# Attention and feed-forward stacks: split rotations, reordered work on all engines, a different norm guard and layer-norm gain operation

## The edit

VectorE: the two multiplications of a rotation, by cosine and by sine, become separate pieces, so that other work can stand between them; `denominators` is split from its reciprocal and moves to the head of the tile; the norm guard, a `tensor_scalar` maximum with 1e-24, becomes a reduction by maximum over pairs (sum, 1e-24), with the constants set once; layer norm's gain and offset changes from `tensor_scalar` to `scalar_tensor_tensor` and moves behind the subtraction of the maxima in tiles with `e == 0`; the reciprocal of the norms and the scaling of the queries move behind the subtraction of the maxima, and the reciprocal of the deviations moves ahead of them. TensorE: in `e == 0` the key product comes ahead of `spread_roots`. ScalarE: in `e == 0` the copy of the keys comes ahead of the squares, and the exponentials come before `gates`; in `e == 1` deviations, values and exponentials come before `output_out`. GpSimd: the carried keys come ahead of the tables, and the softmax weights ahead of both additions of the rotations. SyncE: the copies of the values wait for the attention product in both tiles.

```diff
+        self.n2 = sb("n2", [P, 2 * HEADS, 2])
...
+        self.nc.gpsimd.memset(self.n2[:, :, :], 1e-24)
...
                             load_x(0, e)
                     else:
                         load_x(p + 1, e)
-                    if e == 1 and S3[e]:
-                        sp.wait_ge(oT_sb, T - 1)
+                    if S3[e]:
+                        sp.wait_ge(o_mm, T - 1)
                     sp.dma_start(vB[WIN:P, e, :], vA[0:P - WIN, e, :]).then_inc(vB_dma, 16)
                     sp.dma_start(vB[0:WIN, e, :], vA[P - WIN:P, 1 - e, :]).then_inc(vB_dma, 16)
                 if isinstance(p, int) and L + 1 < DEPTH:
...
                 if S2:
                     query_transposes()
                 if e == 0:
+                    if S1:
+                        key_product()
                     if FP:
                         spread_roots()
-                    if S1:
-                        key_product()
                     if S2:
                         key_transposes()
                     if S4:
...
                 if S2:
                     queries_out()
-                if S1:
-                    query_squares()
-                if S2:
-                    keys_out()
-                if S1:
-                    key_squares()
-                if S3:
-                    weights_out()
                 if e == 0:
-                    if FS:
-                        centred_squares()
+                    if S2:
+                        keys_out()
                     if S1:
-                        norm_roots()
+                        query_squares()
+                        key_squares()
                     if S3:
-                        output_out()
-                    if S1:
-                        values_out()
-                    if FP:
-                        gates()
-                else:
+                        weights_out()
                     if S1:
                         norm_roots()
                         values_out()
                     if S3:
                         output_out()
+                    if S2:
+                        exponentials()
+                    if FP:
+                        gates()
+                    if FS:
+                        centred_squares()
+                else:
+                    if S1:
+                        query_squares()
+                    if S2:
+                        keys_out()
+                    if S1:
+                        key_squares()
+                    if S3:
+                        weights_out()
+                    if S1:
+                        norm_roots()
                     if FS:
                         deviations()
-                if S2:
-                    exponentials()
+                    if S1:
+                        values_out()
+                    if S2:
+                        exponentials()
+                    if S3:
+                        output_out()
             walk(act, pair)
...
                 for e in range(2):
                     tile_step(L, p, G, e, S1, S2[e], S3[e], S4[e], FS, FP)
-            def rotate(x, slot, T, e, done):
+            def turn_cos(x, slot, e):
                 src = ps[slot][:, :].rearrange("p (h d) -> p h d", d=DH)
                 cos = tab[:, e, 2 * x, :].rearrange("p (a d) -> p a d", a=1)
                 nc.vector.tensor_tensor(rot1[:, x, :].rearrange("p (h d) -> p h d", d=DH), src,
                                         cos.to_broadcast([P, HEADS, DH]), ALU.mult)
+
+            def turn_sin(x, slot, e, done):
+
                 half = DH // 2
                 swapped = ps[slot][:, :].rearrange("p (h a d) -> p h a d", a=2, d=half)[:, :, ::-1, :]
                 sin = tab[:, e, 2 * x + 1, :].rearrange("p (o a d) -> p o a d", o=1, a=2)
...
                 Lf, pf = back(L, p, 3)
                 pz = back(L, p, 2)[1]
-                def rotate_queries():
+                def queries_cos():
                     dve.wait_ge(q_mm, T + 1)
                     dve.wait_ge(tab_done, T + 1)
                     wait(dve, q_n, T)
-                    rotate(0, 3, T, e, q_rot)
+                    turn_cos(0, 3, e)
+
+                def queries_sin():
+                    turn_sin(0, 3, e, q_rot)
                 def normalise():
                     dve.wait_ge(xr_mm, G - 2)
                     nc.vector.tensor_tensor(xm[:, :], xc[:, :], ps[2][:, CH:CH + PAIR], ALU.mult).then_inc(xm_done, 1)
+
+                def gain():
                     dve.wait_ge(xm_done, G - 2)
                     wait(dve, hg_mm, G - 3)
-                    nc.vector.tensor_scalar(xn[:, :], xm[:, :], lng[:, Lf:Lf + 1], lnb[:, Lf:Lf + 1],
-                                            ALU.mult, ALU.add).then_inc(xn_done, 1)
+                    nc.vector.scalar_tensor_tensor(xn[:, :], xm[:, :], lng[:, Lf:Lf + 1],
+                                                   lnb[:, Lf:Lf + 1].to_broadcast([P, PAIR]), ALU.mult, ALU.add
+                                                   ).then_inc(xn_done, 1)
                 def gate():
                     dve.wait_ge(ha_mm, G - 2)
...
+                def inverse_denominators():
...
-                def rotate_keys():
+                def keys_cos():
...
-                    rotate(1, 1, T, e, k_rot)
+                    turn_cos(1, 1, e)
...
+                def keys_sin():
+                    turn_sin(1, 1, e, k_rot)
...
-                    nc.vector.tensor_reduce(n2[:, 0:HEADS], heads(sq[:, 0, :]), AX.X, ALU.add).then_inc(q_n2, 1)
+                    nc.vector.tensor_reduce(n2[:, 0:HEADS, 0], heads(sq[:, 0, :]), AX.X, ALU.add).then_inc(q_n2, 1)
...
-                    nc.vector.tensor_reduce(n2[:, HEADS:2 * HEADS], heads(sq[:, 1, :]), AX.X, ALU.add
+                    nc.vector.tensor_reduce(n2[:, HEADS:2 * HEADS, 0], heads(sq[:, 1, :]), AX.X, ALU.add
...
+                def guard_norms():
+                    dve.wait_ge(q_n2, T + 1)
...
-                    nc.vector.tensor_scalar(nx[:, :], n2[:, :], 1e-24, None, ALU.max).then_inc(n_max, 1)
+                    nc.vector.tensor_reduce(nx[:, :], n2[:, :, :], AX.X, ALU.max).then_inc(n_max, 1)
...
                                                               own(g.zb, h, pf * PAIR, PAIR), ALU.add, ALU.add)
                     last.then_inc(za_done, 1)
-                if S1:
-                    rotate_queries()
                 if e == 0:
+                    if S3:
+                        denominators()
+                        inverse_denominators()
+                    if S1:
+                        queries_cos()
+                        keys_cos()
                     if FP:
                         normalise()
-                    if S3:
-                        denominators()
                     if S1:
-                        rotate_keys()
+                        queries_sin()
+                        keys_sin()
                     if S4:
                         add_attention()
                     if S1:
                         norms()
                     if FS:
                         centre()
+                    if S1:
+                        guard_norms()
+                    if S2:
+                        maxima()
+                        subtract_maxima()
+                    if FP:
+                        gain()
+                    if S1:
+                        inverse_norms()
+                        scale_queries()
                 else:
+                    if S3:
+                        denominators()
+                    if S1:
+                        queries_cos()
                     if FP:
                         gate()
+                    if S1:
+                        queries_sin()
                     if S3:
-                        denominators()
+                        inverse_denominators()
                     if S4:
                         add_attention()
                     if S1:
-                        rotate_keys()
+                        keys_cos()
+                        keys_sin()
                         norms()
-                if S2:
-                    maxima()
-                if S1:
-                    inverse_norms()
-                if S2:
-                    subtract_maxima()
-                if S1:
-                    scale_queries()
-                if e == 1:
+                        guard_norms()
+                    if S2:
+                        maxima()
+                        subtract_maxima()
                     if FS:
                         inverse_deviations()
+                    if S1:
+                        inverse_norms()
+                        scale_queries()
                     if FP:
                         add_feed_forward()
...
-                if S1:
...
-                    if L == 0 and isinstance(p, int) and p == 2 and e == 0:
-                        pool.wait_ge(rope_in, 16)
-                    nc.gpsimd.tensor_tensor(
```

(17 more changed lines are left out.)

## The computation

```python
def attn_layer(x, Wqkv, qs, ksc, Wo):              # 16 heads of 64, windows of 32 tokens
    qkv = x @ Wqkv
    q, k, v = jnp.split(qkv, 3, -1)                # split by head with sh()
    q = l2norm(q) * qs                             # l2norm: t / maximum(norm(t), 1e-12)
    k = l2norm(k) * ksc
    q = q * cos * scale + rotate_half(q) * sin * scale
    k = k * cos * inv + rotate_half(k) * sin * inv
    out = local_attention(q, k, v)                 # own window and the one before, softmax
    return out.transpose(0, 2, 1, 3).reshape(b, n, INNER) @ Wo

def ffn_layer(x, g, bln, W1, b1, W2, b2):
    mu = x.mean(-1, keepdims=True)
    var = ((x - mu) ** 2).mean(-1, keepdims=True)
    xn = (x - mu) / jnp.sqrt(var + 1e-05) * g + bln
    a, gate = jnp.split(xn @ W1 + b1, 2, -1)
    return a * jax.nn.gelu(gate, approximate=False) @ W2 + b2

# a stack: for each of DEPTH = 6 layers
x = attn_layer(shift_tokens(x), ...) + x
x = ffn_layer(shift_tokens(x), ...) + x

# the program: x is (1, 2048, 128), float32
x = x + convolution(layernorm(x))
x = x + stack(layernorm(x))
x = x + causal_attention(layernorm(x))
x = x + stack(layernorm(x))
```

## Where the time went without the edit

| | before |
|---|---|
| median of 3 runs | 4350.95 us (4348.88 to 4365.84) |
| the profiled execution: its time, its span | 4350.86 us, 4349.1 us |
| mean granted TensorE clock | 0.971 |
| busy: TensorE matmul, its weight loads | 3911.3 us (90%), 2746.8 us (63%) |
| busy: VectorE, ScalarE, GpSimd | 3562.5 us (82%), 3124.5 us (72%), 2112.6 us (49%) |
| VectorE, `xn` (L857), layer-norm gain and offset, `tensor_scalar`, x96 | 198.3 us, mean 2065 ns |
| VectorE, `qn` (L925), scaling of queries, x192 | 395.0 us, mean 2057 ns |
| VectorE, norm guard (L899), `tensor_scalar`, x192 | 35.8 us, mean 186 ns |
| GpSimd, tables `tab` (L1011), x192 | 323.7 us, mean 1686 ns |
| GpSimd, scaled keys `kn` (L1038), x192 | 367.3 us, mean 1913 ns |

### Its profile

How to read it: one execution, slowest core, us unless ns; L and a number is a source line. 1 busy time by engine, 2 the same in 40 slices (tenths; PEclk the granted TensorE clock), 3 DMA queues, 4 the chain that set the end, 5 groups by cost and what they waited for, 6 DMA issues and landing times. The chain is left out here.

```text
span 4349.1 us, 104157 instructions
## 1 busy us (share of the span) xinstructions
PE 3911.3 (90%) x42696; PEld 2746.8 (63%) x42696; DVE 3562.5 (82%) x4401; ACT 3124.5 (72%) x4047; POOL 2112.6 (49%) x1197
## 2 busy tenths in 40 slices
PE   5899999999999999966888869999999999999997
PEld 4577777777777777642333346777777777777775
DVE  4788888888888888846777468888888888888884
ACT  1677777777777777722666647777777777777774
POOL 1655555555555555510000046555555555555552
PEclk8999999999999999976999989999999999999998
DMA  2111111111111111101010021111111111111110
GB/s 85 53 38 33 58 33 48 44 33 53 38 33 58 33 34 34 32 34 36 26 34 29 15 82 52 33 53 39 33 58 33 40 52 33 52 40 33 34 33 20
DMA packets 96176, 177.74 MB, mean 41 GB/s; under 512 B 19708, under 2 KB 62200, under 8 KB 93944
## 3 DMA queue, kind: packets, MB, share of 16 engines
q1 hardware_dynamic: 93784, 172.53, 13.1%
q10 hardware_dynamic: 2080, 0.79, 0.1%
HBM read 54.38 MB, written 4.26 MB: 13 GB/s over the span
## 5 line engine op out<-in xcount | busy, mean ns | idle before, releaser
L1025 POOL TENSOR_TENSOR f_rot<-f_rot 128x1024 f32<-128x1024 f32 x192 | 452.7, 2358 | 489.7 <-DVE f_rot L838 489.7
L1038 POOL TENSOR_TENSOR f_kn<-f_rot,f_ny 128x1024 f32<-128x1024 f32 x192 | 367.3, 1913 | 618.4 <-DVE f_ny L913 618.4
L833 DVE TENSOR_TENSOR f_rot<-f_ps,f_tab 128x1024 f32<-128x1024 f32 x384 | 464.4, 1209 | 191.0 <-PE f_ps L474 148.5
L1033 POOL TENSOR_TENSOR f_rot<-f_rot 128x1024 f32<-128x1024 f32 x192 | 454.7, 2368 | 137.9 <-DVE f_rot L838 137.9
L1543 ACT ACTIVATE ca_pt<-ca_ps 128x256 f32<-128x256 f32 (+3 forms) x928 | 328.4, 425 | 241.1 <-PE ca_ps L1568 153.7
L1029 POOL TENSOR_TENSOR f_prob<-f_prob,f_sinv 128x1024 f32<-128x1024 f32 x192 | 365.5, 1903 | 213.7 <-DVE f_sinv L876 213.7
L838 DVE TENSOR_TENSOR f_rot<-f_ps,f_tab 128x1024 f32<-128x1024 f32 x384 | 465.6, 1212 | 0.0
L743 ACT ACTIVATE f_aT<-f_ps 64x1024 f32<-64x1024 f32 x384 | 390.8, 1018 | 95.3 <-PE f_ps L565 88.0
L736 ACT ACTIVATE f_sq<-f_ps 128x1024 f32<-128x1024 f32 x192 | 196.9, 1025 | 361.7 <-DVE f_rot L838 361.7
L1717 DVE TENSOR_REDUCE ca_mpart<-ca_ps 128x1 f32<-128x1024 f32 (+7 forms) x384 | 338.3, 908 | 130.8 <-PE ca_ps L1584 66.8
L717 ACT ACTIVATE f_qT<-f_ps 64x1024 f32<-64x1024 f32 x384 | 389.3, 1014 | 68.1 <-PE f_ps L482 65.9
(11 more groups left out here) (175 smaller groups left out, 8380.2 us busy)
## 6 DMA issues: line engine op xcount, KB each, us to landing
f_vB<-f_vA SPq DMA_DIRECT2D x192, 384.0 KB, 3.6
f_vB<-f_vA SPq DMA_DIRECT2D x192, 128.0 KB, 3.4
f_w_qkv<-in_Wqkv SPq DMA_DIRECT2D x12, 1536.0 KB, 8.5
f_xst<-za SPq DMA_DIRECT2D x192, 64.0 KB, 1.8
f_w_o<-in_Wo SPq DMA_DIRECT2D x12, 512.0 KB, 5.1
f_w<-in_W SPq DMA_DIRECT2D x12, 341.0 KB
f_rope<-in_rope SPq DMA_DIRECT2D x2, 1536.0 KB, 12.4
parts_scratch<-ca_part SPq DMA_DIRECT2D x6, 512.0 KB, 2.6
```

Source lines behind the costliest of these rows:

```text
L833: nc.vector.tensor_tensor(rot1[:, x, :].rearrange("p (h d) -> p h d", d=DH), src, cos.to_broadcast([P, HEADS, DH]), ALU.mult)
L1025: nc.gpsimd.tensor_tensor(rot1[:, 0, :], rot1[:, 0, :], rot2[:, 0, :], ALU.add).then_inc(q_add, 1)
L1033: nc.gpsimd.tensor_tensor(rot1[:, 1, :], rot1[:, 1, :], rot2[:, 1, :], ALU.add).then_inc(k_add, 1)
L1038: nc.gpsimd.tensor_tensor(heads(kn[:, e, :]), heads(rot1[:, 1, :]), each_head(ny[:, HEADS:2 * HEADS]), ALU.mult).then_inc(k_n, 1)
```

## Expected

The prediction took nearly saturated TensorE to bound the stacks, with VectorE following closely. The 89.3 us wait for the softmax weights goes, about 15 us come back, giving 75 us: 4276 us, range 4195 to 4365.

## Measured

New time over old: 0.9758, so faster.

The kernel after takes 4245.4 us (4241.52 to 4260.01) against 4349.91 us for the kernel before on the same chip: a ratio of 0.9758, 95% interval 0.9733 to 0.9783. That is 104.5 us less, where 75 had been forecast.

The account below looks back on a forecast made before the run.

Parts of the forecast that it names:

- TensorE is nearly saturated in the stacks, and its idle time is what there is to win: TensorE in the two stacks: waits of 89.3 and 76.3 us, together 166 us, are about all a reordering can give.
- VectorE's long operations are waits for GpSimd: VectorE in the stacks: gain and scaling of queries wait for GpSimd through SBUF operands; gain should fall from 2.23 to 0.475 us.
- the two that the prediction named: VectorE's gain, ending just after GpSimd's addition, and its scaling of queries, ending 1.08 us after GpSimd's scaled keys.
- The 89 us wait for the softmax weights would go because the denominators move to the head of the tile: TensorE's wait for GpSimd's softmax weights: early denominators make the weights ready before TensorE asks, so 89.3 us go.
- 10 to 20 us would be given back by late gates and late tables: Odd-tile gates behind exponentials delay the projection, and GpSimd's tables come late for the first rotation: 10 to 20 us back.
- The way to the other side: Scaled queries and keys start together; GpSimd first costs VectorE 173 us on 192 tiles, about 4390 us; slower by over 0.5%: 0.14.
- 168 us freed: VectorE's gain, moved to where GpSimd is idle, costs about 0.475 us instead of 2.23, freeing 1.75 us a pair, 96 pairs.

## Afterwards

### Why the prediction was right, and where a step of it was not

The main cause of the outcome is that layer norm's gain operation no longer stands on VectorE while GpSimd adds rotations. Moving this operation alone, to a place ahead of the reciprocal that starts GpSimd's scaled keys, took the kernel before from 4350 to 4263 us, 87 of the 104.5 us. It was written as a `scalar_tensor_tensor` there, which makes no difference: as a `tensor_scalar` in the kernel after the time is the same (4244.6 and 4245.4 us). Point by point:

- **TensorE is nearly saturated in the stacks, and its idle time is what there is to win.** Right. Its busy time hardly changed (3911.3 and 3915.4 us). A pair of tiles went from 36.3 to 35.3 us, 1.0 us on about 90 pairs.
- **VectorE's long operations are waits for GpSimd.** Right for the two that the prediction named. In the kernel before, 90 of the 96 gains ran beside GpSimd's addition and ended 0.15 us after it; the other 6 took 411 ns. The scaled queries ended 1.08 us after GpSimd's scaled keys. With GpSimd idle the gain took 476 ns in place of 2065, and as the old `tensor_scalar` 404 ns. Put behind the start of the scaled keys it took 1213 to 1216 ns, and the kernel after turned from 4245 into 4443 us.
- **The 89 us wait for the softmax weights would go because the denominators move to the head of the tile.** This step failed in its reason, so that its size came out right is in part luck. With only the gain moved, and denominators and exponentials where they had been, the wait fell from 89.3 to 7.5 us. And the kernel after, with exponentials and denominators put back behind the pieces that they had been moved ahead of, had only 11.7 us of this wait; it took 4334 us, for other waits. What TensorE waited for is VectorE's residual addition, which stands behind the gain and frees the PSUM that the transposes write. A pair of the trace before:

```profile
1301.00 2.22 DVE L857 TENSOR_SCALAR f_xn<-f_xm,f_lng,f_lnb 128x256 f32<-128x256 f32 x1
...
1304.71 1.91 POOL L1029 TENSOR_TENSOR f_prob<-f_prob,f_sinv 128x1024 f32<-128x1024 f32 x1 [1.65 <-DVE f_sinv L876]
...
1306.76 0.57 DVE L887 TENSOR_TENSOR zb<-za,f_ps 64x128 f32<-64x128 f32 x2
...
1307.43 1.06 PE L565 MATMUL f_ps<-ident,f_prob 128*128 128x128 f32 x8 [0.90 <-POOL f_prob L1029]
```

The weights were ready at 1306.62, the addition ended at 1307.33, and TensorE started at 1307.43. The profile names GpSimd for this wait, but in 90 of the 92 places where TensorE waited here for over half a microsecond it started 0.10 us after VectorE's addition, and mostly some 0.8 us after GpSimd's weights.
- **10 to 20 us would be given back by late gates and late tables.** This term was mis-sized: nothing was given back. From the 4th pair to the last tile the two stacks together took 90 us less, as much as the 89.3 us of the wait. The gates are late, and the projection waits 76.8 us for them. But this replaced the 76.3 us wait of the key product for the gated product one for one, since both stand in the same stretch of the odd tile: what the projection waits, the key product behind it no longer does. The tables are late as well: VectorE idles 48.5 us for them, which does not show in the time of the steady pairs. This term is about half of the way from the 75 us forecast to 104.5.
- **What the sum left out: the stretches outside the steady pairs.** They are the other half, 14 us in the profiled executions. The time from the first query product to the fourth pair went from 96.5 to 92.8 us in the first stack and from 94.4 to 93.3 in the second; from the last tile of the first stack to the first of the second it went from 719.9 to 715.6 us, and from the last tile of the second to the end of the program from 93.1 to 86.9 us, while the first stack began 1.4 us later. With the gain moved alone the first and the last of these are 96.3 and 93.5 us, so they are what that move does not give. Which of the other moves brings them was not isolated.
- **The way to the other side: GpSimd goes first for the operands of its scaled keys, and VectorE loses 0.9 us a tile.** It went the other way. VectorE starts 0.05 us earlier and takes 1226 ns, GpSimd takes 2939 instead of 1913. The 4390 us named for this case do not follow from the terms given either: 173 us lost against 168 us freed leave VectorE 5 us worse. And VectorE's time here weighed little: with the gain moved alone the queries took 2058 ns and the kernel 4263 us; with the reciprocal moved too they took 1225 ns and the kernel 4276 us. 160 us less in the queries' records were worth nothing there.
- **Is it the operation or its place?** Its place. With `tensor_scalar` put back at the new place the kernel took 4244.6 us, against 4245.4. The new guard of the norms costs 216 ns a tile where the old one took 186, and its cost was not measured on its own.

### What to carry to other kernels

Where VectorE and GpSimd work at the same time, an operation's duration in the profile can hold its wait for the other engine: compare the mean with an operation of the same size elsewhere, and look at what the other engine ends at the same moment. Not every operation waits. In the kernel before, the scaled queries (two operands in SBUF) and the gain did; the sum of the softmax weights, a reduction of 1,024 columns from SBUF, took 1.21 us with GpSimd busy beside it (98 tiles) and without (94 tiles), and so did the rotations, with one operand in PSUM (1.22 us). Then move the short one into the other's idle stretch, and count the operations that start the other engine as part of the order: ahead of the reciprocal the gain brought 87 us, two places later it cost 198. Of the time that an engine loses in this way, what paid here was the part ahead of a wait of the saturated engine.

### What was not expected of the hardware

Short waits of TensorE can cost more than their own length. With the gain alone moved behind the reciprocal, TensorE waited 2.54 to 2.63 us in every pair, and after 12 of the 41 such waits in the steady part of the first stack the granted clock stood at half; with the gaps of 0.7 to 1.3 us of the kernels before and after it stayed at 1.00 there. The length of the gap does not decide alone, and what else does was not found. Pairs took about 38.0 us, or 39.6 to 39.8 us where the clock fell. The stretches around one gap that it fell after, at 1070.2 to 1072.8 us (busy time of TensorE, its weight loads, VectorE, ScalarE and GpSimd, then the granted clock, the DMA share and GB/s):

```profile
core 0: us, PE busy (x) PEld busy (x) DVE busy (x) ACT busy (x) POOL busy (x), PEclk, DMA share, GB/s
1065.00:1070.00 5.00, 5.00 (x77) 3.65 (x78) 2.64 (x4) 3.89 (x5) 0.73 (x1) 1.00 0.01 3
1070.00:1074.20 4.20, 1.66 (x14) 1.32 (x11) 4.10 (x4) 3.29 (x4) 3.66 (x3) 0.97 0.10 30
1074.20:1077.00 2.80, 2.80 (x8) 2.03 (x8) 0.18 (x1) 0.00 (x0) 0.65 (x1) 0.50 0.57 165
1077.00:1080.00 3.00, 3.00 (x16) 1.92 (x15) 0.93 (x1) 2.80 (x5) 0.00 (x0) 0.94 0.00 0
1080.00:1085.00 5.00, 3.95 (x25) 2.79 (x24) 4.67 (x10) 3.68 (x4) 3.27 (x2) 1.00 0.01 2
```

For some 3 us after the gap the clock stands at 0.50, that is 1.2 instead of 2.4 GHz, and the gate half of the feed-forward product takes 2.77 us there instead of 1.46. That is where most of the further 1.7 us of the longer pairs goes. So the move cost 198 us, although the new wait of 237 us came with 82 us less of the one for the weights.

GpSimd's tables had been read as an operation of 1.69 us. They take 0.72 us where no scaled queries run beside them. In the trace before they began at 1004.75, while the scaled queries ran to 1005.87, and ended at 1006.46, 0.59 us after them.
